# Moving two elementwise subtractions of the RWKV projection phase from VectorE to GpSimd, with a second buffer for the token difference

## Chip, cores and metric

The kernel runs on 8 cores of one Trainium2 chip, all with the same program, each on its own sequence of 2048 tokens with 1024 channels. The metric is the device time in microseconds of the slowest core. Engines are called TensorE (PE in the profile), VectorE (DVE), ScalarE (ACT), GpSimd (POOL) and SyncE (SP, which issues DMAs).

## The reference, cut to what matters

The input is layer-normed; a recurrent layer (RWKV-6 style, 16 heads of 64) gives s, a two-layer local-attention transformer with GEGLU gives the gate, and the output is x + s * silu(gate). The change touches only the projections at the front of the recurrent layer:

```python
xx = concat([zeros, x[:, :-1]], axis=1) - x          # token difference
xxx = x + xx * tmx
t5 = tanh(xxx @ maa_w1).reshape(B, T, 5, 32)
m = einsum('btfe,fec->fbtc', t5, maa_w2)
xw, xk, xv, xr, xg = (x + xx * (tm_f + m[f]) for f in (w, k, v, r, g))
r = xr @ Wr;  k = xk @ Wk;  v = xv @ Wv;  g = silu(xg @ Wg)
w = tdecay + tanh(xw @ td_w1) @ td_w2                # decay = exp(-exp(w))
```

The decay is used in the form of its running sum within a chunk of 128 tokens: with ld = exp(w) and q its running sum, k is multiplied by exp(q) and r by exp(ld - q).

## The kernel before

The program is a sequence of phases: phase0 (layer norm and transposition), phase1 (the projections above), phase2 (the recurrence in chunks), phase3 (output projection), phase4 (the transformer) and phase5 (the gate). Every instruction is written out by hand with `emit(engine, function, waits, incs)`; each engine runs its own list strictly in the order in which it was emitted, and engines meet only at semaphores. A wait on `(sv, None)` means the value that the semaphore has when the instruction is emitted, so all earlier increments. `set_guard(key, sem)` notes such a value under a name and `guard(key)` waits for it; it is the way in which a buffer is given free.

phase1 lies between about 122 and 1170 us. `tile_pass(it, pass2)` handles 256 tokens (TS), channels on partitions in 8 groups (ct). Pass 1 makes the operands for decay, k and r in 8 tiles, then w_v and w_g are loaded over w_k and w_r by two DMAs from GpSimd's queue (L606, L610), and pass 2 makes v and g in 8 tiles. The semaphores are sv (VectorE), sa (ScalarE), sm (TensorE), sl (GpSimd).

One tile in pass 1:

- L376 (VectorE, 8 times): xx = shifted xn - xn, two bf16 inputs in SBUF, fp32 out. L380 (VectorE, 8 times, alternating with L376): xxx = xx * tmx + xn, both inputs in SBUF.
- L391 (TensorE): five groups of 8 matmuls, xxx @ maa_w1; each group waits for all eight xxx. L398 (ScalarE): tanh into t5f.
- L411 (TensorE), L416 (VectorE: (PSUM + tm) * xx into e1b), L421 (GpSimd: + xn into oper), 24 times in pass 1, 16 times in pass 2.
- L431 to L460: the decay: matmuls, exp into ld (L446, ScalarE), running sum q (L452, VectorE).
- k loop (8 rounds): L471 (TensorE), L477 and L481 (ScalarE), L484 (VectorE).
- r loop (8 rounds): 8 matmuls of L495 (TensorE); te = ld - q (L500, VectorE, two fp32 inputs in SBUF); e1 = exp(te) (L504, ScalarE); fRQ = PSUM * e1 (L507, VectorE); rkub = PSUM * u * kf (L510, VectorE); twice a small matmul (L519) and a copy of 2 columns (L523, VectorE). te waits for `(sv, None)`, that is for the last copy of the round before.
- three stores from SyncE.

In pass 2 the tile is L376/L380, L391/L398, L411/L416/L421 (16 times), then 64 matmuls 512 wide (L558) for v and g, copied by L569 and L575 (ScalarE) and L578 (VectorE), then two stores.

The xx of a tile may be overwritten when the last L421 of the tile before is done (guard ("xx", ct), set to sl).

Of the kernel before, what the change touches and what calls it, by code (L numbers as in the profile page):

```python
# [9 lines left out]
AF = mybir.ActivationFunctionType  # L10
ALU = mybir.AluOpType
# [79 lines left out]
class Builder:  # L91
# [234 lines left out]
    def phase1(self):  # L326
        p, T, d = self.p, self.T, self.dram
        TS = 256
# [1 line left out]
        self.dvec = self.af.alloc(self.NTT * 16)  # L330
        self.e3 = self.af.alloc(8 * self.NCHK)
        m = self.af.mark(); mb = self.ab.mark()
        xx = self.af.alloc(8 * TS)
        kf = self.af.alloc(8 * TS)
        ld = self.af.alloc(8 * TS)
        q = self.af.alloc(8 * TS)
        teb = [self.af.alloc(TS) for _ in range(2)]
        e1b = [self.af.alloc(TS) for _ in range(2)]
        e2b = [self.af.alloc(TS) for _ in range(2)]
        qlb = self.af.alloc(2)  # L340
        xxx = self.ab.alloc(8 * TS)
# [8 lines left out]
        sv = self.sem("p1_v")  # L350
# [16 lines left out]
        def tile_pass(it, pass2):  # L367
            t0 = it * TS
            c0g = (it * TS) // L
            G = self.guard; SG = self.set_guard  # L370
            for ct in range(8):
                w0 = G(("xx", ct)) + (self.p0_done + [
                    (self.sem("consts"), self.c_sem_target),
                    (self.sem("consts_v"), self.cv_sem_target)]
                    if (it == 0 and not pass2 and ct == 0) else [])
                p.emit("vector", lambda v, ct=ct, t0=t0: v.tensor_tensor(  # L376
                    xx[:, ct * TS:(ct + 1) * TS], self.xn_view(ct, t0, TS, shift=1),
                    self.xn_view(ct, t0, TS), ALU.subtract),
                    waits=w0, incs=[(sv, 1)])
                p.emit("vector", lambda v, ct=ct, t0=t0: v.scalar_tensor_tensor(  # L380
                    xxx[:, ct * TS:(ct + 1) * TS], xx[:, ct * TS:(ct + 1) * TS],
                    self.vecs["tmx"][:, ct:ct + 1], self.xn_view(ct, t0, TS),
                    ALU.mult, ALU.add), waits=G(("xxx", ct)) + [(sv, None)], incs=[(sv, 1)])
            xxx_done = sv.n
            for f5 in range(5):
                pb = self.ps[f5 % 2]
                po = 0
                def t5mm(t, f5=f5, pb=pb, po=po):
                    last = None
                    for k in range(8):  # L390
                        last = t.matmul(pb.ap()[0:32, po:po + TS],  # L391
                                        self.maa_w1[:, k * 160 + f5 * 32:k * 160 + f5 * 32 + 32],
                                        xxx[:, k * TS:(k + 1) * TS],
                                        start=(k == 0), stop=(k == 7))
                    return last
                p.emit("tensor", t5mm, waits=[(sv, xxx_done), (self.rwkv_w, None)] +
                       G(("t5ps", f5 % 2)), incs=[(sm, 1)])
                p.emit("scalar", lambda sc, f5=f5, pb=pb, po=po: sc.activation(  # L398
                    t5f[f5][0:32, :], pb.ap()[0:32, po:po + TS], AF.Tanh),
                    waits=[(sm, None)] + G(("t5f", f5)), incs=[(sa, 1)])  # L400
                SG(("t5ps", f5 % 2), sa)
            fmap = {0: "tmw", 1: "tmk", 2: "tmv", 3: "tmr", 4: "tmg"}
            fs = [2, 4] if pass2 else [0, 1, 3]
# [1 line left out]
            for fi, f in enumerate(fs):  # L405
                nmv = fmap[f]
                ob = oper[fi] if not pass2 else oper[fi % 2]
                t5a_cnt = sa.n
                for ct in range(8):
                    pb = self.ps[2 + ct % 2]  # L410
                    p.emit("tensor", lambda t, f=f, ct=ct, pb=pb: t.matmul(  # L411
                        pb.ap()[:, 0:TS], self.maa_w2[0:32, f * C + ct * 128:f * C + ct * 128 + 128],
                        t5f[f][0:32, :], start=True, stop=True),
                        waits=[(sa, t5a_cnt)] + G(("pk", ct % 2)), incs=[(sm, 1)])
                    zb = e1b[ct % 2]
                    p.emit("vector", lambda v, ct=ct, zb=zb, pb=pb, nmv=nmv: v.scalar_tensor_tensor(  # L416
                        zb, pb.ap()[:, 0:TS], self.vecs[nmv][:, ct:ct + 1],
                        xx[:, ct * TS:(ct + 1) * TS], ALU.add, ALU.mult),
                        waits=[(sm, None)] + G(("e1b", ct % 2)), incs=[(sv, 1)])
                    SG(("pk", ct % 2), sv)  # L420
                    p.emit("gpsimd", lambda g_, ct=ct, zb=zb, ob=ob, t0=t0: g_.tensor_tensor(  # L421
                        ob[:, ct * TS:(ct + 1) * TS], zb, self.xn_view(ct, t0, TS), ALU.add),
                        waits=[(sv, None)] + G(("oper", ob.offset, ct)), incs=[(sl, 1)])
                    SG(("e1b", ct % 2), sl)
            oper_done = sl.n
            if not pass2:
# [62 lines left out]
                for ct in range(8):  # L489
                    pb = self.ps[2 + ct % 2]  # L490
                    ob2 = oper[2]
                    def rmm(t, ct=ct, pb=pb, ob2=ob2):
                        last = None
                        for k in range(8):
                            last = t.matmul(pb.ap()[:, 0:TS],  # L495
                                            self.Wslot[1][:, k * C + ct * 128: k * C + ct * 128 + 128],
                                            ob2[:, k * TS:(k + 1) * TS], start=(k == 0), stop=(k == 7))
                        return last
                    p.emit("tensor", rmm, waits=[(sl, oper_done)] + G(("pk", ct % 2)), incs=[(sm, 1)])
                    p.emit("vector", lambda v, ct=ct, te=teb[ct % 2]: v.tensor_tensor(  # L500
                        te, ld[:, ct * TS:(ct + 1) * TS], q[:, ct * TS:(ct + 1) * TS], ALU.subtract),
                        waits=[(sv, None)] + G(("teb", ct % 2)), incs=[(sv, 1)])
                    SG(("ld", ct), sv)
                    p.emit("scalar", lambda sc, ct=ct, te=teb[ct % 2], e1=e1b[ct % 2]: sc.activation(  # L504
                        e1, te, AF.Exp), waits=[(sv, None)] + G(("e1b", ct % 2)), incs=[(sa, 1)])
                    SG(("teb", ct % 2), sa)
                    p.emit("vector", lambda v, ct=ct, pb=pb, e1=e1b[ct % 2]: v.tensor_tensor(  # L507
                        fRQ[:, ct * TS:(ct + 1) * TS], pb.ap()[:, 0:TS], e1, ALU.mult),
                        waits=[(sa, None), (sm, None)] + G(("fRQ", ct)), incs=[(sv, 1)])
                    p.emit("vector", lambda v, ct=ct, pb=pb: v.scalar_tensor_tensor(  # L510
                        rkub, pb.ap()[:, 0:TS], self.vecs["u_"][:, ct:ct + 1],
                        kf[:, ct * TS:(ct + 1) * TS], ALU.mult, ALU.mult),
                        waits=[(sv, None)] + G(("rkub",)), incs=[(sv, 1)])
                    SG(("pk", ct % 2), sv)
                    SG(("e1b", ct % 2), sv)
                    SG(("kf", ct), sv)
                    for ts_ in range(2):
                        tt = it * 2 + ts_
                        p.emit("tensor", lambda t, ts_=ts_, ct=ct: t.matmul(  # L519
                            self.pw[1].ap()[:, 960:962], rkub[:, ts_ * 128:(ts_ + 1) * 128],  # L520
                            self.blockones, start=True, stop=True),
                            waits=[(sv, None)] + G(("pw1d",)), incs=[(sm, 1)])
                        p.emit("vector", lambda v, tt=tt, ct=ct: v.tensor_copy(  # L523
                            self.dvec[:, tt * 16 + 2 * ct: tt * 16 + 2 * ct + 2],
                            self.pw[1].ap()[:, 960:962]),
                            waits=[(sm, None)], incs=[(sv, 1)])
                        SG(("pw1d",), sv)
                    SG(("rkub",), sm)
# [1032 lines left out]
```

How the kernel before makes its waits and increments, by code:

```python
    def replay(self, engine_name, eng):  # L49
        waited = {}
        for waits_f, fn, incs_f in self.ops[engine_name]:
            for h, v in waits_f:
                if v > 0 and waited.get(id(h), -1) < v:
                    eng.wait_ge(h, v)
                    waited[id(h)] = v
            inst = fn(eng)
            for h, k in incs_f:
                assert inst is not None, "op with incs must return an instruction"
                inst.then_inc(h, k)
```

## Time and profile before

| | us |
|---|---|
| median of the kernel before (2 runs) | 5034.72 (5033.36 to 5036.07) |
| the profiled execution | 5033.55 |
| its span, slowest core | 5031.7 |
| spans of the 8 cores | 5004.8 to 5031.7 |

The span runs from the first to the last instruction of the slowest core; the profiled execution's own time holds 1.85 us more. Durations below come from that one execution. The granted clock is given as a share of 2.4 GHz (0.50 is 1.2 GHz).

### The profile page before, as it was taken

What the parts mean: (1) busy time and instruction counts of PE and PEld (TensorE: products, weight loads), DVE (VectorE), ACT (ScalarE), POOL (GpSimd) and SP (SyncE); (2) the same over time, 40 slices, a digit from 0 to 9 for tenths busy, and PEclk for the clock granted to TensorE, in tenths of its full rate; (3) what the DMA queues carried; (4) which work ended last, traced back from release to release, by engine and by line L of the source; (5) the groups of instructions that cost most, each with busy time, mean ns of one, the idle gap of its engine ahead of it and who ended that gap; (6) DMA issues with size and microseconds to landing.
All of it is one profiled execution on the core that took longest, in us unless ns stands there. A gap on an engine that the chain in (4) does not pass through costs nothing.

```text
span 5031.7 us, 40333 instructions; the slowest of 8 cores (5004.8 to 5031.7 us)
## 1 busy us (share of the span) xinstructions
PE 2384.6 (47%) x11764; PEld 1134.9 (23%) x11904; DVE 2005.2 (40%) x4831; ACT 736.2 (15%) x1566; POOL 389.2 (8%) x450
## 2 busy tenths in 40 slices
PE   1555555663111152444443599663443442698741
PEld 0232322321111121111111244321111110343320
DVE  4444444334666613433335322123433335221233
ACT  2121211110000011121221111002122121111010
POOL 0212111221111100000000000000000000000000
PEclk9665656775555586656556799886655656899875
DMA  5100002001111141000000330330000000332314
GB/s 120 34 9 17 9 17 51 26 26 48 42 36 38 26 95 27 0 1 0 1 1 0 59 84 38 97 79 0 0 1 0 1 1 0 67 84 70 79 57 167
DMA packets 154389, 189.84 MB, mean 38 GB/s; under 512 B 67296, under 2 KB 106592, under 8 KB 154144
## 3 DMA queue, kind: packets, MB, share of 16 engines
q1 hardware_dynamic: 121216, 131.79, 8.2%
q0 software_dynamic: 32960, 55.48, 6.8%
q8 instruction: 101, 1.65, 0.1%
q14 instruction: 112, 0.92, 0.1%
HBM read 181.91 MB, written 60.82 MB: 48 GB/s over the span
## 4 chain that ended last, share of the span: by engine, by line
PE 42%; DVE 26%; issue 10%; ACT 9%; DMA 8%; POOL 4%; DVEq 1%; SPq 0%; ACTq 0%; POOLq 0%
PE ps L1274 12%; PE ps L1328 6%; PE ps L997 4%; PE pw L1085 4%; ACT arena_b L1092 4%; POOL arena_b L421 3%; PE pw L558 2%; DVE arena_f L1049 2%; PE ps L391 2%; PE ps L495 2%; DMA arena_b<-w2p 2%; DMA arena_f<-s_d 2%; PE pw L1111 1%; PE ps L1156 1%; DVE arena_f L741 1%
## 5 line engine op out<-in xcount | busy, mean ns | idle before, releaser
L1274 PE MATMUL ps<-arena_b 128*128 128x512 bf16 x2758 | 612.9, 382 | 98.8 <-DMA arena_b<-w1p 84.7
L1274 PEld LDWEIGHTS ps<-arena_b 128*128 128x128 bf16 x2816 | 277.2, 99 | 436.8 <-issue 110.2
L1328 PE MATMUL ps<-arena_b 128*128 128x512 bf16 x1380 | 311.1, 386 | 106.8 <-DMA arena_b<-w2p 105.3
L1289 DVE SCALAR_TENSOR_TENSOR arena_b<-ps,arena_f,arena_b 128x512 bf16<-128x512 f32 x176 | 132.0, 751 | 547.2 <-ACT arena_b L1284 527.4
L1085 PE MATMUL pw<-arena_b 64*128 64x128 bf16 (+1 forms) x448 | 188.2, 425 | 278.1 <-ACT arena_b L1092 272.7
L997 PE MATMUL ps<-arena_b 128*128 128x512 bf16 x746 | 226.8, 470 | 141.5 <-DVE arena_b L988 138.9
L421 POOL TENSOR_TENSOR arena_b<-arena_f,arena_b 128x256 bf16<-128x256 f32 x320 | 204.6, 654 | 884.8 <-DVE arena_f L416 869.3
L1097 DVE TENSOR_TENSOR arena_b<-arena_b,arena_f 128x128 bf16<-128x128 bf16 x448 | 130.7, 293 | 338.9 <-ACT arena_b L1092 337.5
L1092 ACT ACTIVATE arena_b<-pw 128x128 bf16<-128x128 f32 (+1 forms) x448 | 195.3, 437 | 416.0 <-PE pw L1085 415.9
L1063 PE MATMUL ps<-arena_b 128*128 128x128 bf16 x256 | 37.4, 301 | 451.8 <-DVE arena_b L1055 451.8
L416 DVE SCALAR_TENSOR_TENSOR arena_f<-ps,arena_f 128x256 f32<-128x256 f32 x320 | 153.2, 484 | 193.9 <-PE ps L411 138.0
L722 PE MATMUL pw<-arena_b 128*128 128x64 bf16 x256 | 29.0, 240 | 376.2 <-DVE arena_b L712 376.2
L1328 PEld LDWEIGHTS ps<-arena_b 128*128 128x128 bf16 x1408 | 139.4, 99 | 278.5 <-issue 118.0
L1284 ACT ACTIVATE arena_b<-ps,arena_f 128x512 bf16<-128x512 f32 x176 | 121.0, 687 | 493.7 <-PE ps L1274 493.7
L1043 POOL TENSOR_TENSOR arena_f<-arena_f,arena_b 128x512 f32<-128x512 f32 x64 | 89.4, 1396 | 1270.9 <-DVE arena_f L1035 1270.9
L391 PE MATMUL ps<-arena_b 128*32 128x256 bf16 x640 | 109.6, 353 | 144.2 <-DVE arena_b L380 144.0
L1022 DVE TENSOR_REDUCE arena_f<-arena_f 128x8 f32<-128x512 f32 x64 | 43.9, 686 | 306.8 <-ACT arena_f L1018 306.8
L411 PE MATMUL ps<-arena_b 32*128 32x256 bf16 x320 | 103.3, 331 | 117.8 <-DVE arena_f L416 105.7
L997 PEld LDWEIGHTS ps<-arena_b 128*128 128x128 bf16 x768 | 89.8, 119 | 269.6 <-issue 220.1
L1085 PEld LDWEIGHTS pw<-arena_b 64*128 64x128 bf16 x448 | 45.1, 102 | 417.3 <-issue 412.9
L1005 ACT ACTIVATE arena_b<-ps 128x512 bf16<-128x512 f32 x32 | 19.2, 600 | 804.7 <-PE ps L997 804.7
L1063 PEld LDWEIGHTS ps<-arena_b 128*128 128x128 bf16 x256 | 22.2, 127 | 474.3 <-issue 474.3
(168 smaller groups left out, 3500.0 us busy)
## 6 DMA issues: line engine op xcount, KB each, us to landing
h_d<-arena_b SPq DMA_DIRECT2D x44, 512.0 KB, 2.6
arena_b<-h_d SPq DMA_DIRECT2D x16, 1408.0 KB, 6.1
arena_f<-x SPq DMA_DIRECT2D x32, 512.0 KB, 4.6
arena_b<-w1p POOLq DMA_DIRECT2D x4, 3072.0 KB, 23.3
arena_b<-w2p POOLq DMA_DIRECT2D x4, 2816.0 KB, 22.6
arena_b<-w1p POOLq DMA_DIRECT2D x4, 2560.0 KB, 26.7
arena_b<-rq_d SPq DMA_DIRECT2D x16, 512.0 KB, 5.1
s_d<-arena_f SPq DMA_DIRECT2D x16, 512.0 KB, 2.6
```

The source lines that it names most:

```text
L391: last = t.matmul(pb.ap()[0:32, po:po + TS], self.maa_w1[:, k * 160 + f5 * 32:k * 160 + f5 * 32 + 32], xxx[:, k * TS:(k + 1) * TS], start= ...
L411: p.emit("tensor", lambda t, f=f, ct=ct, pb=pb: t.matmul(pb.ap()[:, 0:TS], self.maa_w2[0:32, f * C + ct * 128:f * C + ct * 128 + 128], t5f ...
L416: p.emit("vector", lambda v, ct=ct, zb=zb, pb=pb, nmv=nmv: v.scalar_tensor_tensor(zb, pb.ap()[:, 0:TS], self.vecs[nmv][:, ct:ct + 1], xx[: ...
L421: p.emit("gpsimd", lambda g_, ct=ct, zb=zb, ob=ob, t0=t0: g_.tensor_tensor(ob[:, ct * TS:(ct + 1) * TS], zb, self.xn_view(ct, t0, TS), ALU ...
L997: last = t.matmul(pb.ap()[:], zwin[:, k * 512 + ts_ * 128: k * 512 + ts_ * 128 + 128], wqkv_sb[:, k * 1536 + wh * 512: k * 1536 + (wh + 1) ...
L1085: p.emit("tensor", lambda t, kf_src=kf_src, r0=r0, ic=ic, ts_=ts_, tq0=tq0, span=span, slot=slot: t.matmul(slot, kf_src[r0:r0 + 64, ic * 5 ...
L1092: p.emit("scalar", lambda sc, slot=slot, ab_=ab_, oo=oo, span=span: sc.activation(ab_[:, oo:oo + span], slot, AF.Exp, scale=8.0), waits=[( ...
L1097: p.emit("vector", lambda v, ab_=ab_, oo=oo, mko=mko, msk=msk: v.tensor_tensor(ab_[:, oo + mko: oo + mko + 128], ab_[:, oo + mko: oo + mko ...
L1274: last = t.matmul(pb.ap()[:], wb[:, k * 1536 + (2 * pi + agi) * 128: k * 1536 + (2 * pi + agi) * 128 + 128], z1[:, k * T + tt4 * 512: k * ...
L1284: p.emit("scalar", lambda sc, i_glob=i_glob, pg=pg, gb=ggb[step % 2]: sc.activation(gb, pg.ap()[:], AF.Gelu, bias=b1v[:, 2 * i_glob + 1:2 ...
L1289: p.emit("vector", lambda v, hb=hb, tt4=tt4, i_glob=i_glob, pa=pa, gb=ggb[step % 2]: v.scalar_tensor_tensor(hb[:, tt4 * 512:(tt4 + 1) * 51 ...
L1328: last = t.matmul(pb.ap()[:], wb2[:, k * C + ctO * 128: k * C + ctO * 128 + 128], hs[:, k * 512:(k + 1) * 512], start=(k == 0), stop=(k == ...
```

## The change

xx (L376, L380 in the changed file) and te (L500, L504 in the changed file) are issued on GpSimd instead of VectorE and increment sl instead of sv; their readers wait for sl. xx gets a second buffer, used by tiles in turn, and the guards of xx, xxx and t5f are kept by the parity of the tile. xxx and t5f stay single buffers under a new name. In the changed file all lines from L376 on are 4 further down: L384 is the old L380, L420 the old L416, L425 the old L421, L395 the old L391.

```diff
--- before.py
+++ after.py
@@ -330,7 +330,7 @@
         self.dvec = self.af.alloc(self.NTT * 16)
         self.e3 = self.af.alloc(8 * self.NCHK)
         m = self.af.mark(); mb = self.ab.mark()
-        xx = self.af.alloc(8 * TS)
+        xx2 = [self.af.alloc(8 * TS) for _ in range(2)]
         kf = self.af.alloc(8 * TS)
         ld = self.af.alloc(8 * TS)
         q = self.af.alloc(8 * TS)
@@ -338,9 +338,9 @@
         e1b = [self.af.alloc(TS) for _ in range(2)]
         e2b = [self.af.alloc(TS) for _ in range(2)]
         qlb = self.af.alloc(2)
-        xxx = self.ab.alloc(8 * TS)
+        xxx1 = self.ab.alloc(8 * TS)
         oper = [self.ab.alloc(8 * TS) for _ in range(3)]
-        t5f = [self.ab.alloc(TS) for _ in range(5)]
+        t5f1 = [self.ab.alloc(TS) for _ in range(5)]
         tw = self.ab.alloc(TS)
         rkub = self.ab.alloc(TS)
         fRQ = self.ab.alloc(8 * TS)
@@ -368,19 +368,23 @@
             t0 = it * TS
             c0g = (it * TS) // L
             G = self.guard; SG = self.set_guard
+            par = it % 2
+            xx = xx2[par]
+            xxx = xxx1
+            t5f = t5f1
             for ct in range(8):
-                w0 = G(("xx", ct)) + (self.p0_done + [
+                w0 = G(("xx", par, ct)) + (self.p0_done + [
                     (self.sem("consts"), self.c_sem_target),
                     (self.sem("consts_v"), self.cv_sem_target)]
                     if (it == 0 and not pass2 and ct == 0) else [])
-                p.emit("vector", lambda v, ct=ct, t0=t0: v.tensor_tensor(
+                p.emit("gpsimd", lambda g_, ct=ct, t0=t0, xx=xx: g_.tensor_tensor(
                     xx[:, ct * TS:(ct + 1) * TS], self.xn_view(ct, t0, TS, shift=1),
                     self.xn_view(ct, t0, TS), ALU.subtract),
-                    waits=w0, incs=[(sv, 1)])
+                    waits=w0, incs=[(sl, 1)])
                 p.emit("vector", lambda v, ct=ct, t0=t0: v.scalar_tensor_tensor(
                     xxx[:, ct * TS:(ct + 1) * TS], xx[:, ct * TS:(ct + 1) * TS],
                     self.vecs["tmx"][:, ct:ct + 1], self.xn_view(ct, t0, TS),
-                    ALU.mult, ALU.add), waits=G(("xxx", ct)) + [(sv, None)], incs=[(sv, 1)])
+                    ALU.mult, ALU.add), waits=G(("xxx", par, ct)) + [(sl, None)], incs=[(sv, 1)])
             xxx_done = sv.n
             for f5 in range(5):
                 pb = self.ps[f5 % 2]
@@ -397,7 +401,7 @@
                        G(("t5ps", f5 % 2)), incs=[(sm, 1)])
                 p.emit("scalar", lambda sc, f5=f5, pb=pb, po=po: sc.activation(
                     t5f[f5][0:32, :], pb.ap()[0:32, po:po + TS], AF.Tanh),
-                    waits=[(sm, None)] + G(("t5f", f5)), incs=[(sa, 1)])
+                    waits=[(sm, None)] + G(("t5f", par, f5)), incs=[(sa, 1)])
                 SG(("t5ps", f5 % 2), sa)
             fmap = {0: "tmw", 1: "tmk", 2: "tmv", 3: "tmr", 4: "tmg"}
             fs = [2, 4] if pass2 else [0, 1, 3]
@@ -413,10 +417,10 @@
                         t5f[f][0:32, :], start=True, stop=True),
                         waits=[(sa, t5a_cnt)] + G(("pk", ct % 2)), incs=[(sm, 1)])
                     zb = e1b[ct % 2]
-                    p.emit("vector", lambda v, ct=ct, zb=zb, pb=pb, nmv=nmv: v.scalar_tensor_tensor(
+                    p.emit("vector", lambda v, ct=ct, zb=zb, pb=pb, nmv=nmv, xx=xx: v.scalar_tensor_tensor(
                         zb, pb.ap()[:, 0:TS], self.vecs[nmv][:, ct:ct + 1],
                         xx[:, ct * TS:(ct + 1) * TS], ALU.add, ALU.mult),
-                        waits=[(sm, None)] + G(("e1b", ct % 2)), incs=[(sv, 1)])
+                        waits=[(sm, None), (sl, None)] + G(("e1b", ct % 2)), incs=[(sv, 1)])
                     SG(("pk", ct % 2), sv)
                     p.emit("gpsimd", lambda g_, ct=ct, zb=zb, ob=ob, t0=t0: g_.tensor_tensor(
                         ob[:, ct * TS:(ct + 1) * TS], zb, self.xn_view(ct, t0, TS), ALU.add),
@@ -497,12 +501,12 @@
                                             ob2[:, k * TS:(k + 1) * TS], start=(k == 0), stop=(k == 7))
                         return last
                     p.emit("tensor", rmm, waits=[(sl, oper_done)] + G(("pk", ct % 2)), incs=[(sm, 1)])
-                    p.emit("vector", lambda v, ct=ct, te=teb[ct % 2]: v.tensor_tensor(
+                    p.emit("gpsimd", lambda g_, ct=ct, te=teb[ct % 2]: g_.tensor_tensor(
                         te, ld[:, ct * TS:(ct + 1) * TS], q[:, ct * TS:(ct + 1) * TS], ALU.subtract),
-                        waits=[(sv, None)] + G(("teb", ct % 2)), incs=[(sv, 1)])
-                    SG(("ld", ct), sv)
+                        waits=[(sv, None)] + G(("teb", ct % 2)), incs=[(sl, 1)])
+                    SG(("ld", ct), sl)
                     p.emit("scalar", lambda sc, ct=ct, te=teb[ct % 2], e1=e1b[ct % 2]: sc.activation(
-                        e1, te, AF.Exp), waits=[(sv, None)] + G(("e1b", ct % 2)), incs=[(sa, 1)])
+                        e1, te, AF.Exp), waits=[(sl, None)] + G(("e1b", ct % 2)), incs=[(sa, 1)])
                     SG(("teb", ct % 2), sa)
                     p.emit("vector", lambda v, ct=ct, pb=pb, e1=e1b[ct % 2]: v.tensor_tensor(
                         fRQ[:, ct * TS:(ct + 1) * TS], pb.ap()[:, 0:TS], e1, ALU.mult),
@@ -542,9 +546,9 @@
                 sst_t = sst.n
                 for ct in range(8):
                     SG(("fRQ", ct), sst); SG(("fKK", ct), sst)
-                    SG(("xx", ct), sl); SG(("xxx", ct), sm)
+                    SG(("xx", par, ct), sl); SG(("xxx", par, ct), sm)
                 for f5 in range(5):
-                    SG(("t5f", f5), sm)
+                    SG(("t5f", par, f5), sm)
             else:
                 for fi, (f, dst, silu) in enumerate(((2, fV, False), (4, fG, True))):
                     ob = oper[fi % 2]
@@ -592,9 +596,9 @@
                 for ts_ in range(2):
                     SG(("fV", ts_), sst); SG(("fG", ts_), sst)
                 for ct in range(8):
-                    SG(("xx", ct), sl); SG(("xxx", ct), sm)
+                    SG(("xx", par, ct), sl); SG(("xxx", par, ct), sm)
                 for f5 in range(5):
-                    SG(("t5f", f5), sm)
+                    SG(("t5f", par, f5), sm)
 
         for it in range(NTIL):
             tile_pass(it, pass2=False)
```

The places where instructions move. First GpSimd's row from the start of phase1 to the middle of tile 1 of pass 1 (arena_b is the bf16 SBUF memory, arena_f the fp32 one). Before:

```order
L318 DMA arena_b<-td_w 64x1024
L321 DMA arena_b<-td_w 128x8x64
L421 TENSOR_TENSOR arena_b<-arena_f,arena_b 128x256 x192
L606 DMA arena_b<-w_v 128x8x1024
L610 DMA arena_b<-w_g 128x8x1024
L421 TENSOR_TENSOR arena_b<-arena_f,arena_b 128x256 x128
```

With the change, the first tiles of pass 1:

```order
L321 DMA arena_b<-td_w 128x8x64
L380 TENSOR_TENSOR arena_f<-arena_b 128x256 x8
L425 TENSOR_TENSOR arena_b<-arena_f,arena_b 128x256 x24
L504 TENSOR_TENSOR arena_f<-arena_f 128x256 x8
L380 TENSOR_TENSOR arena_f<-arena_b 128x256 x8
L425 TENSOR_TENSOR arena_b<-arena_f,arena_b 128x256 x24
```

The eight xx (L380) of a tile stand behind the eight te (L504) of the tile before. Then GpSimd from the end of pass 1 into pass 2, with the change:

```order
L504 TENSOR_TENSOR arena_f<-arena_f 128x256 x8
L610 DMA arena_b<-w_v 128x8x1024
L614 DMA arena_b<-w_g 128x8x1024
L380 TENSOR_TENSOR arena_f<-arena_b 128x256 x8
L425 TENSOR_TENSOR arena_b<-arena_f,arena_b 128x256 x16
L380 TENSOR_TENSOR arena_f<-arena_b 128x256 x8
L425 TENSOR_TENSOR arena_b<-arena_f,arena_b 128x256 x16
```

The xx of tile 0 of pass 2 stand behind the two weight loads; those of the later tiles behind the L425 of the tile before. Last, VectorE at the end of a tile of pass 1, where the end of the r loop meets the next tile's xx and xxx. Before:

```order
L500 TENSOR_TENSOR arena_f<-arena_f 128x256
L507 TENSOR_TENSOR arena_b<-ps,arena_f 128x256
L510 SCALAR_TENSOR_TENSOR arena_b<-ps,arena_f 128x256
L523 COPY arena_f<-pw 128x2 x2
L376 TENSOR_TENSOR arena_f<-arena_b 128x256
L380 SCALAR_TENSOR_TENSOR arena_b<-arena_f,arena_b 128x256
L376 TENSOR_TENSOR arena_f<-arena_b 128x256
```

and with the change:

```order
L511 TENSOR_TENSOR arena_b<-ps,arena_f 128x256
L514 SCALAR_TENSOR_TENSOR arena_b<-ps,arena_f 128x256
L527 COPY arena_f<-pw 128x2 x2
L384 SCALAR_TENSOR_TENSOR arena_b<-arena_f,arena_b 128x256 x8
L420 SCALAR_TENSOR_TENSOR arena_f<-ps,arena_f 128x256 x24
```

The te of each round and the eight xx are gone from VectorE's row, and the eight xxx (L384) stand together.

## Rows read from the trace of the kernel before

**Rows 1.** The page, part 1: busy time, share of the span, instructions

```profile
PE 2384.6 (47%) x11764; PEld 1134.9 (23%) x11904; DVE 2005.2 (40%) x4831; ACT 736.2 (15%) x1566; POOL 389.2 (8%) x450
```

**Rows 2.** Lines up to 2000 us: busy us, mean ns, idle before and its releaser

```profile
L391 PE MATMUL ps<-arena_b 128*32 128x256 bf16 x640 | 109.6, 353 | 144.2 <-DVE arena_b L380 144.0 <-ACT arena_b L398 0.2
...
L507 DVE TENSOR_TENSOR arena_b<-ps,arena_f 128x256 bf16<-128x256 f32 x64 | 27.2, 425 | 64.1 <-PE ps L495 57.2 <-ACT arena_f L504 6.9
```

**Rows 3.** Timeline, pass 1, end of a tile: start us, us, engine, line

```profile
465.21 0.16 DVE L523 COPY arena_f<-pw 128x2 f32<-128x2 f32 x1 [0.42 <-PE pw L519]
465.47 0.42 DVE L500 TENSOR_TENSOR arena_f<-arena_f 128x256 f32<-128x256 f32 x1
465.99 0.42 ACT L504 ACTIVATE arena_f<-arena_f 128x256 f32<-128x256 f32 x1 [3.32 <-DVE arena_f L500]
466.94 0.42 DVE L507 TENSOR_TENSOR arena_b<-ps,arena_f 128x256 bf16<-128x256 f32 x1 [1.04 <-PE ps L495]
...
469.04 0.43 DVE L376 TENSOR_TENSOR arena_f<-arena_b 128x256 f32<-128x256 bf16 x1
...
469.57 0.48 DVE L380 SCALAR_TENSOR_TENSOR arena_b<-arena_f,arena_b 128x256 bf16<-128x256 f32 x1
...
469.98 0.42 DVE L376 TENSOR_TENSOR arena_f<-arena_b 128x256 f32<-128x256 bf16 x1
...
476.05 0.48 DVE L380 SCALAR_TENSOR_TENSOR arena_b<-arena_f,arena_b 128x256 bf16<-128x256 f32 x1
...
476.68 5.81 PE L391 MATMUL ps<-arena_b 128*32 128x256 bf16 x40 [7.84 <-DVE arena_b L380]
```

**Rows 4.** Timeline, pass 2, end of a tile

```profile
947.50 0.42 DVE L376 TENSOR_TENSOR arena_f<-arena_b 128x256 f32<-128x256 bf16 x1
...
954.52 0.48 DVE L380 SCALAR_TENSOR_TENSOR arena_b<-arena_f,arena_b 128x256 bf16<-128x256 f32 x1
955.14 7.18 PE L391 MATMUL ps<-arena_b 128*32 128x256 bf16 x40 [10.07 <-DVE arena_b L380]
```

**Rows 5.** Single lines (min/median/max ns) and timeline, VectorE beside GpSimd

```profile
L1049 DVE TENSOR_TENSOR arena_f<-arena_f,arena_b x128: 424/630/1189, 1937.6 to 4039.2; 128x256 f32<-128x256 f32 x128
...
1937.59 1.72 DVE L1049 TENSOR_TENSOR arena_f<-arena_f,arena_b 128x256 f32<-128x256 f32 x2
1937.63 1.39 POOL L1043 TENSOR_TENSOR arena_f<-arena_f,arena_b 128x512 f32<-128x512 f32 x1 [63.38 <-DVE arena_f L1035]
...
L416 DVE SCALAR_TENSOR_TENSOR arena_f<-ps,arena_f x320: 474/484/486, 137.9 to 1151.1; 128x256 f32<-128x256 f32 x160
```

**Rows 6.** GpSimd's durations: timeline of 14 L421, and lines up to 2000 us

```profile
398.06 9.59 POOL L421 TENSOR_TENSOR arena_b<-arena_f,arena_b 128x256 bf16<-128x256 f32 x14 [69.77 <-DVE arena_f L416]
...
L421 POOL TENSOR_TENSOR arena_b<-arena_f,arena_b 128x256 bf16<-128x256 f32 x320 | 204.6, 654 | 884.8 <-DVE arena_f L416 869.3
...
L794 POOL TENSOR_TENSOR arena_f<-arena_f 128x1024 f32<-128x1024 f32 x16 | 37.4, 2339 | 131.2 <-DVE arena_f L792 131.2
...
L796 DVE SCALAR_TENSOR_TENSOR arena_b<-arena_f,arena_b 128x1024 bf16<-128x1024 f32 x16 | 19.6, 1226 | 42.6 <-POOL arena_f L794 42.6
...
L1043 POOL TENSOR_TENSOR arena_f<-arena_f,arena_b 128x512 f32<-128x512 f32 x6 | 8.4, 1396 | 108.3 <-DVE arena_f L1035 108.3
```

**Rows 7.** Timeline, from pass 1 to pass 2

```profile
816.04 0.93 POOL L606 DMA_DIRECT2D arena_b<-w_v  x1 [54.29 <-PE pw L519]
...
816.97 0.88 POOL L610 DMA_DIRECT2D arena_b<-w_g  x1
...
823.04 0.48 DVE L380 SCALAR_TENSOR_TENSOR arena_b<-arena_f,arena_b 128x256 bf16<-128x256 f32 x1
...
850.72 7.07 PE L558 MATMUL pw<-arena_b 128*128 128x512 bf16 x31 [0.90 <-DMA arena_b<-w_g]
```

**Rows 8.** Windows, pass 2: start:end, length, busy by engine, PEclk, DMA share, GB/s

```profile
945.00:947.00 2.00, 0.08 (x1) 0.00 (x0) 0.64 (x1) 1.02 (x1) 0.00 (x0) 1.00 0.00 0
...
949.00:951.00 2.00, 0.00 (x0) 0.00 (x0) 1.79 (x5) 0.00 (x0) 0.00 (x0) 0.84 0.48 186
951.00:953.00 2.00, 0.00 (x0) 0.00 (x0) 1.79 (x5) 0.00 (x0) 0.00 (x0) 0.50 0.00 0
```

## The prediction

> **What bounds the kernel now.** The page's first part comes first: over the span no engine is busy for even half of the time [rows 1], so what counts is who waits for whom. Next is the view of costliest lines. TensorE's token-shift projection (L391) stood idle for 144.2 us before its 16 starts, and the releaser is VectorE's L380 [rows 2]: 9.0 us per tile pass, open on the critical path. The timeline shows why. At a pass 1 boundary VectorE runs eight pairs L376, L380 in a row, the first starting at 469.04 and the last L380 at 476.05 (0.48 us long), and L391 starts at 476.68 [rows 3]. That is 7.49 us from first start to last end. At a pass 2 boundary it is the same: 947.50 to 954.52 + 0.48, 7.50 us, and TensorE has been idle for 10.07 us when L391 starts at 955.14 [rows 4]. A pair costs 0.93 us because L380 must wait for the end of its own L376 (469.04 to 469.57), while an L376 that waits for nothing starts 0.41 us after the L380 before it (469.57 to 469.98) [rows 3].
>
> The second place is the r loop of pass 1, 8 rounds per tile. One round of the trace: the second L523 copy ends at 465.37, te (L500) runs from 465.47, exp (L504) from 465.99 for 0.42, and fRQ (L507) could start at 466.51, but starts at 466.94, because it waits for the matmul group of L495 [rows 3]. So te has 0.43 us of slack. In the view of lines L507 waited 57.2 us for TensorE; at 1.04 us each [rows 3] that is 55 of 64 rounds, and only the remaining 9, with 6.9 us in all, waited for ScalarE [rows 2]. Eight of these are the first round of each tile, where L495 has long ended.
>
> **Moved subtraction xx, pass 2.** Of each tile pass 8 instructions of 0.42 us leave VectorE, and the eight L380 no longer wait for an instruction just issued. Then they run at the 0.41 us step: 7 x 0.41 + 0.48 = 3.35 us instead of 7.50, if their xx is ready. In tiles 1 to 7 of pass 2 it is: on GpSimd the xx of the next tile stand right behind the L421 of this tile, while TensorE runs the value and gate matmuls and GpSimd has nothing else. What they cost there (8 x 0.685 = 5.5 us) is hidden behind that stretch; were it gone, it would be the case of pass 1 below. What is late next is only the eight L380 themselves. 7 x 4.15 = **29.1 us gained**.
>
> **Moved subtraction xx, pass 1.** Here the eight xx are queued behind the last te. By rows 3 that te starts at about 465.51 (0.14 after the copy) and ends at 466.21; the xx then end every 0.685 us (14 L421 in 9.59 us [rows 6]). VectorE comes free at 469.04, in the middle of xx number 5, which ends at 469.66. Left to themselves the xx would all be ready by 471.7, before the eighth L380 wants it at 471.91, and the gain would be 4.14 us. But a VectorE operation with two SBUF inputs beside a GpSimd operation is seen in the trace: L1049 takes 424 ns at best and 1189 ns at worst for one and the same shape [rows 5]. The GpSimd L1043 beside it runs from 1937.63 to 1939.02, and the pair of L1049 ends at 1937.59 + 1.72 = 1939.31, 0.29 us behind it: the second waited until GpSimd was done. L416, whose one input is in PSUM, shows nothing of this beside L421: 474 to 486 ns over all 320 [rows 5]. So te, fRQ, rkub and the copies have no such partner, but L380 (xx and xn, both in SBUF) against xx does. With turns taken: L380 number 1 ends at 469.95, then a round of 0.685 + 0.29 = 0.975 us each: the last xx at 472.59, the fourth L380 at 472.88, four more at 0.41: 474.52. Before it was 476.53, so 2.0 us per tile. I take the same for tile 0, whose xx may start before the memset of L359 has ended. 8 x 2.0 = **16.0 us gained**; ends 0 and 8 x 4.14 = 33.1.
>
> The Trainium skill (SBUF — State Buffer, section "SBUF: two separate sides") states that VectorE with two SBUF inputs and GpSimd exclude one another for a whole instruction, rather than share. The L1049 rows agree. With that rule the term is 16.0; without it 33.1, which is the first rival.
>
> **Tile 0 of pass 2.** GpSimd first issues the loads of w_v and w_g, which wait for the last matmul of pass 1: at 816.04 and 816.97, free at 817.85 [rows 7]. Only then come the eight xx: two end at 819.22, six rounds of 0.975 bring the last to 825.07, and 0.29 + 0.41 later, at 825.8, the L380 are done, against 823.52 before: 2.3 late. The gate matmuls of this tile stood 0.90 us idle for the landing of w_g (850.72 [rows 7]), which absorbs 0.9. **1.4 us lost**; ends 0 and 7.
>
> **Moved subtraction te.** Behind VectorE 0.14 us and ahead of its reader about 0.18 us pass: L796 waited 42.6 / 16 = 2.66 us for L794 of 2.339 us [rows 6], 0.32 over. GpSimd's time t for 128x256 with two fp32 inputs is not in the trace. Bounds: L421, same width with one bf16 input, 654 ns; a line through L1043 (512 wide, 1396) and L794 (1024 wide, 2339), drawn back to 256, 924 ns. L1043 holds a wait for VectorE, so I stay near the row of the same width and take 0.70 us. Exp then starts at 465.37 + 0.32 + 0.70 = 466.39 instead of 465.99, 0.40 later, under the 0.43 of slack: nothing in 56 rounds. In the 8 first rounds all of it shows: **3.2 us lost**; ends 2.8 and, at 924 ns, 8 x 0.62 + 56 x 0.19 = 15.6. Nothing else waits on GpSimd behind a te: the next te needs the next copy anyway.
>
> The Trainium skill (GPSIMD Engine Reference, section "Elementwise — side-by-side cycle accounting") gives this kind of operation as 1.96 times VectorE's time, measured at 2048 wide. As an estimate by that page te would be 0.83 us and xx 0.82, and the whole would end near 5012. The 654 ns of L421 at this width speak for less.
>
> **Second xx buffer.** Worth nothing by itself: every L421, queued ahead of the next xx on the same engine, has waited for the last reader of xx. Cost nothing either; only addresses move.
>
> **Sum.** -29.1 - 16.0 + 1.4 + 3.2 = -40.5 us. The profiled execution took 5033.55 (span 5031.7 and 1.85 around it), so 4993.1; it lies 1.2 below the median 5034.72, which gives **4994**.
>
> **Rivals.**
> *Nothing is held off.* In pass 1 and in tile 0 of pass 2 the two engines run freely: -33.1 - 29.1 + 0 + 3.2 = -59.0, 4976. For it: every L416 beside L421 is undisturbed. Against: L1049's 1189 ns.
> *The clock stays up.* In pass 2 TensorE's last matmul ends about 945.1, and the granted clock is 0.84 in 949 to 951 and 0.50 in 951 to 953 [rows 8]: it falls to 1.2 GHz at about 950.4, some 5.3 us behind the last matmul. L391 would now start 5.9 us behind it. If the fall comes a little later in some tiles, the 7.18 us of L391 [rows 4], mostly at 1.2 GHz, shrink by up to half, about 2.7 us as an estimate: -40.5 - 7 x 2.7 = -59.4, 4975. Against: it is down before 5.9 us in this tile, and a fall at another moment can cost as much elsewhere.
> *GpSimd is at the upper bound (924 ns).* Step 0.955, round 1.245: at the pass 1 boundary the third xx ends at 469.33, the last at 475.55 and the last L380 at 476.66, 0.13 late; x 8 = +1. Tile 0 of pass 2 +3.5, te +15.6, pass 2 still -29.1: -9, so 5026.
> *Slower: GpSimd becomes the bound of pass 1.* If 128x256 of its work takes what L1043 takes (1.396 us [rows 6]), te adds 1.10: 8 x 1.10 + 56 x 0.67 = 46.3. At the boundary the second xx ends at 469.80, six rounds of 1.72 follow, the last L380 ends at 480.8, 4.3 late; x 8 = 34.4. Tile 0 of pass 2 +7.3, pass 2 -29.1. Sum +58.9, 5094. Between this and the case before it the sign turns at about 1.0 us per operation. Against: 320 L421 of the same width at 654 ns.
> *It doesn't do what it says.* If another input of L391 were as late as L380 (the projection weights, a PSUM bank), nothing would be gained there; but all 144.0 us of its idle time are put down to L380 [rows 2].
>
> **How the numbers follow.** Forecast 0.56, own range 4984 to 5008 (xx in pass 1 at 1 to 3 us per tile, te up to 6). Nothing held off 0.13, clock up 0.12, upper bound 0.13, slower 0.04, no effect 0.02. The range takes in both cases at 4976 and most of the way to 5026: 4970 to 5022. All but the far ends lie within 2%, 4934 to 5135, about what a measurement of this kernel tells from no change: same 0.98, faster 0.01, slower 0.01.
>
> **What would show it.** Pass 2: from the first to the last L384 (the L380 of before) 3.35 us, TensorE's idle time before L391's successor about 5.9 us. Pass 1: this stretch 5 to 6 us, with single L384 of up to 1.2 us beside a GpSimd xx, and TensorE idle some 5.8 us. r loop: rounds still of 3.73 us and ended by TensorE, te near 0.70 us. If te is over 0.73, rounds grow by the excess, and the time goes towards 5026. If L384 in pass 1 keeps 0.41 steps, it goes to 4976. Idle time that grows before L425 or the gate matmuls would mean a wait that I have not seen.

## The result and the profile after

The changed kernel is slower: ratio 1.029 to the kernel before, 95% interval 1.022 to 1.036, where 4994 us was forecast. Its fastest execution took 5169.85 us against 5033.36; the profiled one took 5170.67 us and spans 5168.9 us against 5031.7, 137.2 more. Executions in which the cores of one die ran at a lower granted clock are left out of the ratios and ranges, here and below.

All of it lies in phase1. The first VectorE instruction of phase2 (a memset, L660, before L656) starts at 1311.6 us, before at 1172.8, which is 138.8 later.

The page's first part and the costliest lines up to 1320 us, answering to [rows 1] and [rows 2, 6]:

```profile
PE 2401.6 (46%) x11904; PEld 1132.2 (22%) x11904; DVE 1937.7 (37%) x4639; ACT 737.1 (14%) x1566; POOL 517.2 (10%) x642
```

```profile
L425 POOL TENSOR_TENSOR arena_b<-arena_f,arena_b 128x256 bf16<-128x256 f32 x320 | 208.7, 652 | 474.8 <-DVE arena_f L420 474.8
L420 DVE SCALAR_TENSOR_TENSOR arena_f<-ps,arena_f 128x256 f32<-128x256 f32 x320 | 154.8, 484 | 397.0 <-POOL arena_b L425 274.1 <-PE ps L415 121.7 <-PE pw L435 1.3
...
L395 PE MATMUL ps<-arena_b 128*32 128x256 bf16 x640 | 103.3, 339 | 92.1 <-DVE arena_b L384 91.9 <-ACT arena_b L402 0.2
L380 POOL TENSOR_TENSOR arena_f<-arena_b 128x256 f32<-128x256 bf16 x128 | 78.5, 650 | 115.2 <-DVE arena_b L249 115.2
...
L511 DVE TENSOR_TENSOR arena_b<-ps,arena_f 128x256 bf16<-128x256 f32 x64 | 27.2, 425 | 106.8 <-ACT arena_f L508 93.4 <-PE ps L499 13.4
```

The idle time of L395 fell about as forecast, from 144.2 to 92.1 us (16 starts at the forecast 5.8 or 5.9 would be 93). The durations of L425 and L420 are what they were (652 and 484 ns, before 654 and 484). But L420 now waits 274.1 us for L425, where L416 of the kernel before waited 37.1 us, and L425 waits for L420 in all 320 cases: the two engines take turns. The line of before, from its costliest lines up to 1400 us:

```profile
L416 DVE SCALAR_TENSOR_TENSOR arena_f<-ps,arena_f 128x256 f32<-128x256 f32 x320 | 153.2, 484 | 193.9 <-PE ps L411 138.0 <-POOL arena_b L421 37.1
```

The waits view of the changed kernel shows the turns as a pair, with the total, the count and the longest wait:

```profile
POOL arena_b L425 <- DVE arena_f L420: 474.8, 320, 23.7
...
DVE arena_f L420 <- POOL arena_b L425: 274.1, 303, 1.2
```

In the timeline one round of this loop is 1.36 to 1.41 us (533.91, 535.27, 536.68 below); before, 14 L421 in a row took 9.59 us, 0.69 each [rows 6]:

```profile
533.91 0.48 DVE L420 SCALAR_TENSOR_TENSOR arena_f<-ps,arena_f 128x256 f32<-128x256 f32 x1 [0.95 <-POOL arena_b L425]
...
534.54 0.63 POOL L425 TENSOR_TENSOR arena_b<-arena_f,arena_b 128x256 bf16<-128x256 f32 x1 [0.80 <-DVE arena_f L420]
...
535.27 0.48 DVE L420 SCALAR_TENSOR_TENSOR arena_f<-ps,arena_f 128x256 f32<-128x256 f32 x1 [0.88 <-POOL arena_b L425]
...
535.90 0.67 POOL L425 TENSOR_TENSOR arena_b<-arena_f,arena_b 128x256 bf16<-128x256 f32 x1 [0.73 <-DVE arena_f L420]
...
536.68 0.48 DVE L420 SCALAR_TENSOR_TENSOR arena_f<-ps,arena_f 128x256 f32<-128x256 f32 x1 [0.92 <-POOL arena_b L425]
```

The reason stands in the diff. L420's waits became `(sm, None), (sl, None)`. The second is meant for xx, now made on GpSimd. But `None` takes sl's newest value, and just ahead in the emission stands the L425 of the group before. So L420 of group ct waits until GpSimd has ended group ct - 1, which it doesn't read, and the two e1b buffers, there to let VectorE run ahead, are worth nothing.

Stage times, read from the timelines of one core each (us, typical tile; the next section has the runs e2, e9 and e11):

| | before | after | e2 | e9 | e11 |
|---|---|---|---|---|---|
| pass 1: first to last L420 | 16.4 | 32.4 | 32.3 | 16.3 | 16.3 |
| pass 1: last L420 to the L431 matmuls | -0.9 | -2.3 | -2.3 | -0.9 | -0.9 |
| pass 1: first k matmul to first fRQ | 13.0 | 13.1 | 13.0 | 13.3 | 11.9 |
| pass 1: first fRQ to last copy | 28.4 | 29.0 | 28.4 | 29.0 | 27.9 |
| pass 1: last copy to the next L395 | 7.58 | 4.43 | 7.57 | 4.43 | 3.34 |
| same, tile 0 of pass 2 | 7.92 | 9.49 | 7.57 | 9.49 | 9.49 |
| pass 2: first to last L420 | 10.8 | 21.2 | 21.2 | 10.8 | 10.8 |
| pass 2: last L420 to the L562 matmuls | -0.9 | -2.3 | -2.3 | -0.9 | -0.9 |
| pass 2: last L582 to the next L395 | 7.57 | 3.31 | 7.56 | 3.31 | 3.31 |
| phase2 begins | 1172.8 | 1311.6 | 1359.2 | 1126.6 | 1094.1 |

The lines are named as in the changed kernel; a negative time means that the matmuls start before the last L420 ends. In the pass 2 row of before, two matmul records (L558) of the 64 are missing from each tile, and the start is that of the first weight load.

By these stages the loop costs (16.0 - 1.4) x 8 + (10.4 - 1.4) x 8 = 189 us. From e9 to the changed kernel, between which this wait is the only difference, the start of phase2 moves by 185.0; the rest of the change gives back some 46.

### The profile page after: what moved, and what is told of

It reads as the page before. It is cut to its first block, busy times and chain, and to the rows that moved or that the text cites. A ratio compares the mean times of both kernels' runs of the same rounds, so it can differ in the third digit from the quotient of the medians.

```text
span 5168.9 us, 40584 instructions; the slowest of 8 cores (5141.6 to 5168.9 us)
## 1 busy us (share of the span) xinstructions
PE 2401.6 (46%) x11904; PEld 1132.2 (22%) x11904; DVE 1937.7 (37%) x4639; ACT 737.1 (14%) x1566; POOL 517.2 (10%) x642
## 4 chain that ended last, share of the span: by engine, by line
PE 39%; DVE 26%; issue 10%; ACT 9%; DMA 7%; POOL 6%; DVEq 1%; SPq 0%; ACTq 0%; POOLq 0%
PE ps L1278 12%; PE ps L1332 6%; PE ps L1001 4%; PE pw L1089 4%; ACT arena_b L1096 4%; POOL arena_b L425 3%; DVE arena_f L420 3%; PE pw L562 3%; DVE arena_f L1053 2%; PE ps L395 2%; DMA arena_f<-s_d 2%; DMA arena_b<-w2p 2%; PE ps L1160 1%; PE pw L1115 1%; DVE arena_f L745 1%
## 5 line engine op out<-in xcount | busy, mean ns | idle before, releaser
L1278 PEld LDWEIGHTS ps<-arena_b 128*128 128x128 bf16 x2816 | 277.3, 99 | 436.4 <-issue 110.1
L420 DVE SCALAR_TENSOR_TENSOR arena_f<-ps,arena_f 128x256 f32<-128x256 f32 x320 | 154.8, 484 | 397.0 <-POOL arena_b L425 274.1
L425 POOL TENSOR_TENSOR arena_b<-arena_f,arena_b 128x256 bf16<-128x256 f32 x320 | 208.7, 652 | 474.8 <-DVE arena_f L420 474.8
L1332 PEld LDWEIGHTS ps<-arena_b 128*128 128x128 bf16 x1408 | 139.1, 99 | 276.0 <-issue 114.9
L1001 PEld LDWEIGHTS ps<-arena_b 128*128 128x128 bf16 x768 | 89.6, 119 | 265.8 <-issue 216.3
L395 PE MATMUL ps<-arena_b 128*32 128x256 bf16 x640 | 103.3, 339 | 92.1 <-DVE arena_b L384 91.9
L562 PE MATMUL pw<-arena_b 128*128 128x512 bf16 x512 | 130.1, 422 | 0.0
```

Of the source, the lines that this page charges most:

```text
L395: last = t.matmul(pb.ap()[0:32, po:po + TS], self.maa_w1[:, k * 160 + f5 * 32:k * 160 + f5 * 32 + 32], xxx[:, k * TS:(k + 1) * TS], start= ...
L420: p.emit("vector", lambda v, ct=ct, zb=zb, pb=pb, nmv=nmv, xx=xx: v.scalar_tensor_tensor(zb, pb.ap()[:, 0:TS], self.vecs[nmv][:, ct:ct + 1 ...
L562: last = t.matmul(pb.ap()[:, nh * 512:(nh + 1) * 512], ob[:, k * TS + ts_ * 128: k * TS + ts_ * 128 + 128], wslot[:, k * C + nh * 512: k * ...
L1001: last = t.matmul(pb.ap()[:], zwin[:, k * 512 + ts_ * 128: k * 512 + ts_ * 128 + 128], wqkv_sb[:, k * 1536 + wh * 512: k * 1536 + (wh + 1) ...
L1278: last = t.matmul(pb.ap()[:], wb[:, k * 1536 + (2 * pi + agi) * 128: k * 1536 + (2 * pi + agi) * 128 + 128], z1[:, k * T + tt4 * 512: k * ...
L1332: last = t.matmul(pb.ap()[:], wb2[:, k * C + ctO * 128: k * C + ctO * 128 + 128], hs[:, k * 512:(k + 1) * 512], start=(k == 0), stop=(k == ...
```

## The experiments

Theory A: the wait for the newest sl is the whole loss. Theory B: two-input operations of VectorE and GpSimd hold each other off, so that the work moved to GpSimd is itself the cost.

**e1, the exact wait.**

```diff
                     waits=w0, incs=[(sl, 1)])
+                xx_cnt.append(sl.n)
...
-                        waits=[(sm, None), (sl, None)] + G(("e1b", ct % 2)), incs=[(sv, 1)])
+                        waits=[(sm, None), (sl, xx_cnt[ct])] + G(("e1b", ct % 2)), incs=[(sv, 1)])
```

> The changed kernel, but L420 waits for the sl value of its own xx instead of the newest one. Theory A (L420 waits for the L425 just ahead of it, so VectorE and GpSimd take turns): the L420/L425 loop goes back from 1.38 us to about 0.69 us per round (32.4 to 16.4 us per tile of pass 1, 21.2 to 10.8 in pass 2), and what stays is the xx gain (3.15 us x 7 and 4.25 us x 7) less some 5 us of te: about 4988 us. Theory B (two-input operations of GpSimd and VectorE hold each other off, whatever the wait): no change, about 5170.

The fastest execution was 4988.2 us; ratio 0.996 (0.989 to 1.002), an interval that reaches past 1, so e9 repeats it with more executions.

> The kernel of e1 once more, in more rounds beside e10 and e11. Theory A: 4988 us, a ratio of 0.990 to the kernel before; the interval of e1 reached from 0.9893 to 1.0021.

e9: executions of 4993.1 to 5000.6 us, ratio 0.990 (0.984 to 0.996). One line, one wait, takes back the whole loss: A. The line that had 274.1 us of waiting for GpSimd now has 38.8, about what the kernel before has (37.1). The costliest lines of e9, up to 1400 us (its L427 and L422 are the L425 and L420 above):

```profile
L427 POOL TENSOR_TENSOR arena_b<-arena_f,arena_b 128x256 bf16<-128x256 f32 x320 | 204.5, 653 | 280.6 <-DVE arena_f L422 264.9 <-POOL arena_b L427 0.2
L422 DVE SCALAR_TENSOR_TENSOR arena_f<-ps,arena_f 128x256 f32<-128x256 f32 x320 | 153.3, 483 | 190.6 <-PE ps L417 134.2 <-POOL arena_b L427 38.8
```

**e2, the wait alone** in the kernel before: `waits=[(sm, None)]` of L416 becomes `[(sm, None), (sl, None)]`, and nothing is moved.

> The kernel before with nothing moved, only the wait for the newest sl added to L416. Theory A: the loop of L416 and L421 grows to 1.38 us per round, (16.0 - 1.4) x 8 + (10.5 - 1.75) x 8 = 187 us, so about 5222. Theory B: the wait is harmless, about 5035.

Ratio 1.039 (1.037 to 1.041), 5221 to 5239 us; phase2 begins 186.4 us later. The wait by itself makes the turn-taking, with GpSimd doing no more than before, as the costliest lines of e2 show (its L416 is L420 above):

```profile
L416 DVE SCALAR_TENSOR_TENSOR arena_f<-ps,arena_f 128x256 f32<-128x256 f32 x320 | 154.8, 484 | 398.8 <-POOL arena_b L421 274.7 <-PE ps L411 124.1
```

**e3 and e10, e1 with te back on VectorE** (L500's old two lines), so that xx alone is moved.

> As e1, with te back on VectorE: xx alone is moved. Theory A: some 5 us below e1, about 4983, with rounds of the r loop back at 3.73 us. If the pass 1 boundary is held up by te ahead of xx on GpSimd, it gets shorter too. Theory B: between 5034 and 5170.

> The kernel of e3 once more beside e9. e3 ran at 4974: so te on GpSimd costs about 14 us in this form, of which the r loop shows 0.6 x 8 = 5 and the pass 1 boundary 1.1 x 7 = 8, less 1.0 x 7 that the sums L452 lose. Expected ratio 0.988.

e3: 4973.9 and 4975.5 us. e10: ratio 0.989 (0.985 to 0.994), executions between 4978 and 4985 us. So te on GpSimd costs some 14 us in the form of e1, where 5 were expected. Part of that is what it keeps waiting: without te ahead of it, xx runs straight after L427, during the sums (L458, two SBUF inputs), and the pass 1 boundary is 3.35 us. In its place the first sums beside xx take 1.30 us a pair instead of 0.74, in the timelines of e3 and then of e9:

```profile
236.98 4.84 POOL L381 TENSOR_TENSOR arena_f<-arena_b 128x256 f32<-128x256 bf16 x8
238.97 1.30 DVE L458 TENSOR_TENSOR_SCAN arena_f<-arena_f 128x128 f32<-128x128 f32 x2 [2.76 <-ACT arena_f L452]
```

```profile
239.97 0.74 DVE L458 TENSOR_TENSOR_SCAN arena_f<-arena_f 128x128 f32<-128x128 f32 x2 [2.77 <-ACT arena_f L452]
```

**e4, te alone** moved, in the kernel before.

> The kernel before with te alone moved to GpSimd and no other wait. Theory A: te costs 0.09 to 0.10 us in 56 rounds and 0.5 in 8, some 5 to 9 us: about 5041. Theory B: a good part of the 135 us.

Ratio 1.007 (1.000 to 1.013), best 5048.3: phase2 begins 12.0 us later, more than expected. Rounds are 0.6 to 0.9 us per tile longer, the first fRQ some 0.2 later; the rest is spread over the starts of tiles, and I have not settled it.

**e11, te ahead**: e1 with te waiting for q only.

```diff
-                        waits=[(sv, None)] + G(("teb", ct % 2)), incs=[(sl, 1)])
+                        waits=[(sv, q_done)] + G(("teb", ct % 2)), incs=[(sl, 1)])
```

> As e9, but te waits only for q (ready since the decay stage), not for VectorE's newest instruction. If te's cost is its late start, rounds return to 3.73 us, GpSimd is done with te a round or two earlier, and the eight xxx at the pass 1 boundary go back from 4.34 to 3.3 us: (0.6 + 1.1) x 8 = 14 us below e9, about 4974. If it is GpSimd's duration, rounds stay at 3.82 us.

Ratio 0.988 (0.981 to 0.995), best 4963.4; phase2 begins 32.5 us before e9's (29.4 on the same core), twice what was expected. The boundary gives 1.1 us per tile and the rounds 1.1, but the stretch up to the first fRQ gives 1.4 as well, since the first te now runs during the k loop: in tile 0 it ends at 170.6 us, and the first matmul of the r loop (L502) starts at 176.6. te takes 725 ns as before, so it was its late start that cost. Whatever fRQ (L514) still waits is now for TensorE, in the costliest lines of e11:

```profile
L514 DVE TENSOR_TENSOR arena_b<-ps,arena_f 128x256 bf16<-128x256 f32 x64 | 27.2, 424 | 84.6 <-PE ps L502 84.6
```

**e5, xxx with one SBUF input**, for the hold-off by itself: in e1's L386, `self.xn_view(ct, t0, TS)` becomes `self.ps[3].ap()[:, 0:TS]`.

> As e1, but the eight xxx (L384 of the changed kernel) read a PSUM tile in place of xn, so the VectorE operation has one SBUF input; the sum xx * tmx + xn is left out. Theory A (VectorE with two SBUF inputs is held off by a GpSimd operation): at the end of a pass 1 tile the eight xxx take 3.3 us again instead of 4.34, and in tile 0 of pass 2 they end about 0.6 us after the last xx, so the 9.49 us there become about 7.7. Rival (the xxx wait for their own xx): 4.34 and 9.49 stay.

One execution, 4977.6 us. The eight xxx at a pass 1 boundary and in tile 0 of pass 2, first in the timeline of e9, then in that of e5:

```profile
460.03 4.96 POOL L381 TENSOR_TENSOR arena_f<-arena_b 128x256 f32<-128x256 bf16 x8
...
462.92 4.34 DVE L386 SCALAR_TENSOR_TENSOR arena_b<-arena_f,arena_b 128x256 bf16<-128x256 f32 x8
...
803.30 4.97 POOL L381 TENSOR_TENSOR arena_f<-arena_b 128x256 f32<-128x256 bf16 x8
804.04 6.49 DVE L386 SCALAR_TENSOR_TENSOR arena_b<-arena_f,arena_b 128x256 bf16<-128x256 f32 x8 [2.86 <-POOL arena_f L381]
```

```profile
452.56 4.61 POOL L381 TENSOR_TENSOR arena_f<-arena_b 128x256 f32<-128x256 bf16 x8
...
455.45 3.22 DVE L386 SCALAR_TENSOR_TENSOR arena_b<-arena_f,ps 128x256 bf16<-128x256 f32 x8
...
789.28 4.60 POOL L381 TENSOR_TENSOR arena_f<-arena_b 128x256 f32<-128x256 bf16 x8
790.02 4.45 DVE L386 SCALAR_TENSOR_TENSOR arena_b<-arena_f,ps 128x256 bf16<-128x256 f32 x8 [2.85 <-POOL arena_f L381]
```

4.34 becomes 3.22 us, 6.49 becomes 4.45, and GpSimd too is faster, 4.61 for 4.96. The hold-off is real, costs both sides, and is small: 1.1 us x 7 + 2.0 at these places. By the rule of the Trainium skill that the prediction weighed (SBUF — State Buffer, "SBUF: two separate sides"), one SBUF input takes VectorE out of the contention. The trace agrees: 3.22 us is what the eight take in e9 where no GpSimd operation runs beside them (3.25, in pass 2). As a whole, phase2 of e5 begins 14.0 us before that of e9 on the same core, 4 us more than these places account for; that part is open.

**e6, one xx buffer** (`xx2 = [...] * 2`, parity 0).

> As e1, with one xx buffer in place of two. If the second buffer is worth nothing: same as e1, 4988, with 4.43 us from the last copy to the next L395 in pass 1 and 3.31 in pass 2. If GpSimd's xx had run ahead because of it, these grow.

4.41 and 3.31 us at the boundaries, against 4.43 and 3.31 in e9. A single execution, 5010.4 us, is too little to compare by time, so the stages decide: on core 1 phase2 begins at 1123.0 us, in e9 at 1123.6. The second buffer does nothing here.

**e7 and e8, xx and xxx a tile ahead.** xx of the next tile is emitted right behind this tile's L425, and xxx of the next tile in the r loop (after each round's copies) or ahead of pass 2's gate product, with exact waits for xx; e7 has te on VectorE, e8 te ahead on GpSimd.

```diff
             oper_done = sl.n
+            if it + 1 < NTIL:
+                xx_counts[(it + 1, pass2)] = emit_xx(it + 1, pass2)
+            elif not pass2:
+                xx_counts[(0, True)] = emit_xx(0, True)
...
                     SG(("rkub",), sm)
+                    if nxt is not None:
+                        emit_xxx(nxt[0], ct, xx_counts[nxt])
...
             else:
+                if nxt is not None:
+                    for ct in range(8):
+                        emit_xxx(nxt[0], ct, xx_counts[nxt])
```

> xx on GpSimd with its exact wait, te on VectorE, xx of the next tile right behind this tile's L425, and xxx of the next tile inside the r loop of pass 1 (one per round) and ahead of the gate product in pass 2. Theory A: TensorE no longer waits for xxx at a tile's start: 3.3 us x 8 in pass 1, 6.2 us x 7 in pass 2 gone, tile 0 of pass 2 9 us, so some 75 us below e3: about 4900. If the xxx in the r loop delay fRQ, rounds grow beyond 3.73 us.

> As e7 with te on GpSimd, waiting for q only, so that it can run a round or two ahead. Expected: rounds of 3.73 us or a little less, since exp is always ready, about 4895, within a few us of e7. If GpSimd were in the way of VectorE's xxx, rounds grow.

e7: fastest execution 4905.2 us, ratio 0.973 (0.958 to 0.989). e8: 4890.2, ratio 0.968 (0.951 to 0.985). Both are faster than the kernel before, if not by a sure 2%, and the two intervals overlap. In e8 TensorE's wait for xxx is 15.0 us in place of 144.0 [rows 2], and phase2 begins 142.1 us earlier than before. From the costliest lines of e8 (its L418 is L395 above):

```profile
L418 PE MATMUL ps<-arena_b 128*32 128x256 bf16 x640 | 86.4, 302 | 15.2 <-DVE arena_b L391 15.0 <-ACT arena_b L425 0.2
```

The matmuls themselves also became shorter, 86.4 us in place of 109.6 [rows 2], which no expectation counted. The windows of one such group of pass 2 in the kernel before, the changed kernel and e8 (start:end, length, busy by engine, then the granted clock):

```profile
955.14:962.32 7.18, 7.17 (x40) 5.02 (x40) 0.00 (x0) 1.49 (x4) 0.00 (x0) 0.62 0.00 1
```

```profile
973.55:979.50 5.95, 5.95 (x40) 4.44 (x40) 0.00 (x0) 1.50 (x4) 0.00 (x0) 0.75 0.00 0
```

```profile
870.62:875.16 4.54, 4.54 (x41) 3.79 (x40) 1.22 (x1) 2.41 (x5) 0.00 (x0) 1.00 0.50 196
```

TensorE had been idle for 10.07 us, 5.77 us and not at all ahead of them, and the same 40 matmuls take 7.18, 5.95 and 4.54 us at a granted clock of 0.62, 0.75 and 1.00 (0.50 and 1.00 are the two levels; what lies between is a mean of both). Over tiles 1 to 7 of pass 2 the group takes 49.5 us before, 43.6 in the changed kernel, 46.5 in e9 and 31.8 in e8, so 18 us of e8's 142 come from the clock there.

## Why the prediction was wrong

**The step that failed** is the list of what waits for the moved work. The prediction prices the xx and te that move, the wait of L380, the loads ahead of tile 0 and the buffer. L420 also reads xx, and its changed wait stands in the diff, but its loop has no term: it was put at nothing without a reason. Of what waits on GpSimd, the prediction looked only behind a te ("Nothing else waits on GpSimd behind a te"), not at L420, which now waits for the L425 ahead of it. The missing term is +186 us, larger than all the others together; e2 measured it alone (phase2 186.4 us later), and e9 took it away again (185.0). As a sign of such a thing the prediction had named idle time that grows before L425. In total that time fell, from 884.8 [rows 6] to 474.8 us, since te and xx now fill GpSimd's long pauses; it grew only inside the loop, from none within 14 L421 in a row to 0.73 to 0.80 before each L425.

**The rest of the sum stood as a total**, in part by luck. Without the wait, e9 is at 4993 to 5001 and e1's best at 4988, against 4994. Term by term, e9 against before:

- xx in pass 2: forecast -29.1; measured (7.57 - 3.31) x 7 = -29.8. The eight L384 take 3.25 us there, 3.35 forecast.
- xx in pass 1: forecast -16.0; measured (7.58 - 4.43) x 7 = -22 at the boundaries. The two engines take turns as said, but xx with nothing beside them come every 0.58 us (4.61 / 8), not the 0.685 taken from L421, so that three xxx are held and not four, and a round of xx and xxx takes 0.75 us, not 0.975. Eight xxx need 4.34 us, not 5.5.
- tile 0 of pass 2: +1.4 forecast, as 2.3 late less 0.9 that the wait for w_g would absorb. Measured: 1.6 late from last copy to L397 (9.49 - 7.92), and nothing absorbed, for the wait for w_g is 2.0 us in e9 (0.6 in e11, 0.9 before). That makes +2.7, by another course than the forecast one: the first xxx was held for 3.0 us, as the last section shows.
- te: +3.2 forecast, (0.6 + 0.3) x 8 = +7 measured. Its duration was right, 724 ns for 0.70 us; the handovers around it take 0.21 + 0.15 = 0.36 us, not 0.32. With 0.43 of slack that is just too much: in 56 of the 64 rounds fRQ (L511) is now released by ScalarE (93.4 us of waiting), and it starts 0.10 us later.
- second buffer: nothing, as said (e6).

The terms measured add up to -42 us, those forecast to -40.5: the sizes of xx in pass 1 and of te and tile 0 were off in opposite directions.

**The rivals.** "Nothing is held off" is refuted by e5. "GpSimd is at the upper bound" is refuted by te's 724 ns. "GpSimd becomes the bound of pass 1" has the right sign for the wrong reason: the means are 650 ns for L380, 652 for L425 and 724 for te, and none is near 1 us. "It doesn't do what it says" is refuted by the idle time of L395. "The clock stays up" came true in part: in pass 2 of the changed kernel L395 takes 5.9 to 6.3 us in six of the tiles 1 to 7 and 7.43 in the other, 5.9 us less in all, where the rival had 7 x 2.7. In e9, behind the same idle time of some 5.8 us, the last tiles alternate between 6.0 and 7.3 us (clock 0.75 and 0.61), 3.0 us less in all; what decides between the two, no run here shows.

## What to carry over

When work moves to another engine, list every wait that now names the other semaphore, and for each what else increments it ahead of that place; a wait for "the newest value" is only exact while no unrelated work stands between the producer and the wait. Here such a wait made no instruction longer; it shows as two engines that wait for each other in the waits view, with a round equal to the sum of both durations and both handovers (0.48 + 0.65 + 0.26). Once xx was off VectorE, the larger gain was in emitting it and its reader a tile ahead (phase2 of e8 begins 96 us before that of e9). Whether that order would pay as well with xx left on VectorE, no run here tested.

## What was not expected of the hardware

The hold-off between VectorE and GpSimd also slowed GpSimd (4.61 to 4.96 us for eight xx) and reached the scans L458. In the after trace the 128 L384 range from 362 to 3004 ns with a median of 479, while in e5 the longest is 482. The view of a single line (count, then shortest, median and longest in ns, then its window), of the changed kernel and then of e5:

```profile
L384 DVE SCALAR_TENSOR_TENSOR arena_b<-arena_f,arena_b x128: 362/479/3004, 124.1 to 1263.1; 128x256 bf16<-128x256 f32 x128
```

```profile
L386 DVE SCALAR_TENSOR_TENSOR arena_b<-arena_f,ps x128: 364/476/482, 124.0 to 1069.3; 128x256 bf16<-128x256 f32 x128
```

Of the 30 that are held, 29 take 827 to 861 ns: they take turns with the xx, as the prediction had assumed. The one of 3004 ns is the first of tile 0 of pass 2. In e9 the same instruction takes 3005 ns, from 804.04 to 807.05; one xx is running when it starts, and four more start and end before it is done. There VectorE did not get its turn after each GpSimd operation; why there and not at the other boundaries, the runs don't show.
